# Pseudo-inverse on TensorE: the second product written two quadrants further on, and the two products of a step issued in turn

### What is the reference?

```python
def moore_penrose_inverse(a, iters=6):
    a_abs = jnp.abs(a)
    col = a_abs.sum(axis=-1)
    row = a_abs.sum(axis=-2)
    z = jnp.swapaxes(a, -1, -2) / (jnp.max(col) * jnp.max(row))
    I = jnp.eye(a.shape[-1])
    for _ in range(iters):
        az = a @ z
        z = 0.25 * z @ (13 * I - az @ (15 * I - az @ (7 * I - az)))
    return z
...
attn2_inv = moore_penrose_inverse(attn2)
out = attn1 @ attn2_inv @ (attn3 @ v)
```

### What was edited?

The second product of a problem no longer goes to the quadrant from which its operands are read, but to the quadrant two further on, `quad((q + 2) % 4)`. ACT stores `V` quadrant by quadrant, so the four problems of a group exchange quadrants in pairs in each iteration; after six iterations they are back. The second products now use the pieces (0,2), (1,3), (2,0), (3,1), the first products the same as before. And in the steps that hold both products, the eight groups are gone through once: four matmuls of the first product, four of the second, and so on. The semaphore for the first product (`PV_mm`) is raised with the last of its matmuls, four matmuls before the end of the step; before, it was raised in the step's middle. Number, shape and operands of the matmuls stay as they are, and DVE, ACT, POOL and SP keep their instructions.

```diff
+            def first_of(c, n, q):
+                g = GC * c + n
+                return mm(bank[c % 2][quad(q), 64 * n:64 * n + 64], V[quad(q), g, 0, :], V[quad(q), g],
+                          start=True, stop=True)
+
+            def second_of(c, n, q, last):
+
+                g, w = GC * c + n, M * last
+                return mm(bank[2 + c % 2][quad((q + 2) % 4), 64 * n + w:64 * n + 64], Q[quad(q), g, :],
+                          MM[quad(q), g, 1 if last else 0:2, :], start=True, stop=True)
...
-            def second_product(c, last):
-
-                for g in range(GC * c, GC * c + GC):
+            def second_product(c):
+
+                for n in range(GC):
                     for q in range(4):
-                        i = mm(bank[2 + c % 2][quad(q), 64 * (g % GC) + M * last:64 * (g % GC) + 64],
-                               Q[quad(q), g, :], MM[quad(q), g, 1 if last else 0:2, :], start=True, stop=True)
+                        i = second_of(c, n, q, True)
                 i.then_inc(QM_mm, 1)
+
+            def both_products(c, d, last):
+
+                for n in range(GC):
+                    for q in range(4):
+                        i = first_of(c, n, q)
+                    for q in range(4):
+                        j = second_of(d, n, q, last)
+                i.then_inc(PV_mm, 1)
+                j.then_inc(QM_mm, 1)
 
             first_product(0)
             first_product(1)
@@ -631,20 +650,19 @@
                 for n in range(CH):
                     pe.wait_ge(V_ready, CH * r + (n - 1))
                     pe.wait_ge(MQ_ready, 2).then_inc(MQ_ready, -2)
-                    first_product((n + 2) % CH)
-                    second_product(n, False)
+                    both_products((n + 2) % CH, n, False)
             for n in range(CH):
                 k = steps - CH + n
                 pe.wait_ge(MQ_ready, 2).then_inc(MQ_ready, -2)
                 if n < 2:
                     pe.wait_ge(V_ready, k + 3)
-                    first_product(n + 2)
+                    both_products(n + 2, n, True)
                 else:
                     if n == 2:
                         pe.wait_ge(R_ready, B)
                     convolution(4 * (n - 2))
                     pe.wait_ge(V_ready, k + 3)
-                second_product(n, True)
+                    second_product(n)
```

More of the change, by code:

```diff
@@ L610, in _ @@
             pe.wait_ge(A1_ready, B)
+            def first_of(c, n, q):
[6 more added lines that the diff above has]
+                          MM[quad(q), g, 1 if last else 0:2, :], start=True, stop=True)
             def first_product(c):
-                for g in range(GC * c, GC * c + GC):
+                for n in range(GC):
                     for q in range(4):
-                        i = mm(bank[c % 2][quad(q), 64 * (g % GC):64 * (g % GC) + 64], V[quad(q), g, 0, :],
-                               V[quad(q), g], start=True, stop=True)
+                        i = first_of(c, n, q)
                 i.then_inc(PV_mm, 1)
-            def second_product(c, last):
-                for g in range(GC * c, GC * c + GC):
+            def second_product(c):
+                for n in range(GC):
                     for q in range(4):
-                        i = mm(bank[2 + c % 2][quad(q), 64 * (g % GC) + M * last:64 * (g % GC) + 64],
-                               Q[quad(q), g, :], MM[quad(q), g, 1 if last else 0:2, :], start=True, stop=True)
+                        i = second_of(c, n, q, True)
                 i.then_inc(QM_mm, 1)
+            def both_products(c, d, last):
+                for n in range(GC):
+                    for q in range(4):
+                        i = first_of(c, n, q)
+                    for q in range(4):
+                        j = second_of(d, n, q, last)
+                i.then_inc(PV_mm, 1)
+                j.then_inc(QM_mm, 1)
             first_product(0)
```

### What did one profiled run look like?

One profiled execution on the slowest core, in us unless ns is written; L12 is line 12 of the kernel. 1 busy time (PEld: TensorE's weight loads), 2 busy tenths in 40 slices (PEclk: granted clock), 3 DMA queues, 4 the chain that ended last, 5 costly groups with the idle time before them and its releaser, 6 DMA issues. The chain is left out here.

```text
span 221.8 us, 11179 instructions
## 1 busy us (share of the span) xinstructions
PE 188.8 (85%) x4923; PEld 164.7 (74%) x4923; DVE 132.2 (60%) x393; ACT 94.7 (43%) x253; POOL 73.9 (33%) x153
## 2 busy tenths in 40 slices
PE   1999879999999755999998899999998709999930
PEld 1978757776656645999998779999895409999920
DVE  0435995999882543667775326153689502788880
ACT  2426844688775221333332147242422523666600
POOL 5360005564670000000000009411018610499984
PEclk9999996999999999999999999999999995999995
DMA  5959300000000000000000000009911142010000
GB/s 208 337 153 313 116 0 0 9 0 3 3 0 3 3 6 6 0 0 0 0 0 4 6 0 3 3 9 347 286 17 36 44 130 72 0 38 33 25 4 5
DMA packets 12499, 12.32 MB, mean 56 GB/s; under 512 B 902, under 2 KB 9633, under 8 KB 12467
## 3 DMA queue, kind: packets, MB, share of 16 engines
q1 hardware_dynamic: 11731, 10.81, 15.8%
q0 software_dynamic: 736, 1.06, 1.4%
HBM read 9.79 MB, written 2.53 MB: 56 GB/s over the span
## 5 line engine op out<-in xcount | busy, mean ns | idle before, releaser
L616 PE MATMUL banks<-V 32*32 32x64 f32 x1536 | 27.3, 215 | 8.4 <-issue 7.2
L616 PEld LDWEIGHTS banks<-V 32*32 32x32 f32 x1536 | 23.6, 105 | 10.1 <-issue 10.1
L914 ACT ACTIVATE V<-banks 128x512 f32<-128x512 f32 x20 | 11.9, 597 | 34.4 <-PE banks L624 34.4
L1108 DVE SCALAR_TENSOR_TENSOR MM<-V,banks 128x512 f32<-128x512 f32 x20 | 13.7, 687 | 19.6 <-PE banks L616 19.6
L624 PE MATMUL banks<-MM,WT 32*32 32x64 f32 (+1 forms) x1536 | 25.1, 211 | 0.0
L346 POOL MEMSET WT<- 128x1950 f32 x1 | 1.7, 1735 | 66.4 <-PE banks L624 66.4
L624 PEld LDWEIGHTS banks<-MM,WT 32*32 32x32 f32 x1536 | 22.6, 105 | 0.7 <-issue 0.7
L977 ACT ACTIVATE GG<-banks,b1T 128x128 f32<-128x128 f32 x60 | 17.2, 369 | 11.4 <-PE banks L802 11.4
L802 PE MATMUL banks<-qkl,GG 128*128 128x128 f32 x120 | 17.4, 294 | 1.0 <-DVE GG L1315 1.0
L802 PEld LDWEIGHTS banks<-qkl,GG 128*128 128x128 f32 x120 | 16.2, 211 | 1.6 <-ACT qkl L969 1.6
L816 PE MATMUL banks<-E,GG 128*128 x120 | 16.4, 285 | 0.0
(11 more groups left out here) (218 smaller groups left out, 417.0 us busy)
## 6 DMA issues: line engine op xcount, KB each, us to landing
w1s<-in_L_ffn_w SPq DMA_DIRECT2D x1, 2048.0 KB, 10.9
wqkv<-in_L_attn_w_qkv SPq DMA_DIRECT2D x3, 512.0 KB, 5.3
Tt<-padded_taps SPq DMA_DIRECT2D x1, 1024.0 KB, 5.8
sorted_tokens<-WT SPq DMA_DIRECT2D x1, 975.0 KB, 9.7
WT<-sorted_tokens SPq DMA_DIRECT2D x1, 585.0 KB, 4.8
x_sb<-in_x SPq DMA_DIRECT2D x1, 512.0 KB, 3.9
wfc<-in_L_attn_w_fc SPq DMA_DIRECT2D x1, 512.0 KB, 6.8
A<-in_L_ffn_b SPq DMA_DIRECT2D x1, 512.0 KB, 7.4
```

Source lines behind the costliest of these rows:

```text
L616: i = mm(bank[c % 2][quad(q), 64 * (g % GC):64 * (g % GC) + 64], V[quad(q), g, 0, :], V[quad(q), g], start=True, stop=True)
L914: nc.scalar.mul(V[:, GC * c:GC * c + GC], ps, 0.25).then_inc(V_ready, 1)
L1108: v.scalar_tensor_tensor(out=MM[:, g].rearrange("p g w m -> p (g w m)"), in0=V[:, g].rearrange("p g w m -> p (g w m)"), scalar=ROOT, in1=b ...
```

### What were the times without the change?

| what | us |
|---|---|
| median of 3 runs | 222.99 |
| the three runs | 221.39, 222.99, 223.48 |
| the profiled execution, its own time | 223.56 |
| its span, first to last instruction | 221.8 |
| pseudo-inverse on PE, first product 0 to the transposes of line 655 | 72.97 to 132.95 |
| PE, DVE, ACT busy over the span | 188.8, 132.2, 94.7 |

### What happened to the run time?

Change in run time: -3.7%.

| what, in us | before | after |
|---|---|---|
| median of 4 runs | 223.24 | 215.2 |
| the four runs | 221.39, 222.99, 223.48, 226.15 | 214.52, 214.65, 215.75, 220.31 |
| the profiled execution, its span | 223.56, 221.8 | 214.65, 212.9 |
| start of the pseudo-inverse on PE | 72.97 | 72.02 |
| its start to the entry of the loop | 2.32 | 2.31 |

The ratio is 0.9626, 95% interval 0.9558 to 0.9695; it leaves out the last run of each row, which was disturbed. The kernel became 3.7% faster. In the two profiled executions the pseudo-inverse accounts for 6.6 of the 8.9 us; the 0.95 us ahead of it and 1.31 behind it are looked at in the first experiment.

What follows compares the result with a forecast made beforehand. PE's matmuls bound the pseudo-inverse, late code the loop's first round. Rounds two to five -9.35 and +0.4, first round -0.5, behind the loop -0.4: together -9.85 us, so 213.1 us from the median 222.99; range 209.5 to 217.5.

Steps and rivals of the forecast that it cites:

- Eight pieces side by side: Loop steps on PE: eight array pieces run at once, 9.0 ns a pass, a step 1.15 us (0.90 to 1.25).
- The rival that the change does not do what it says: Loop: passes in one row group take turns or PE looks ahead too little; step stays 1.79 us, time 223; chance 0.09.
- The pieces overlap only in part: Rival, loop: over 10 ns a pass PE stays the bound; 216.8 us at 11 ns, 221.2 at 13; chance 0.08.
- The rule on weight loads: Rival, both products: loads wait for passes in their row group; eight passes 171 ns instead of 111, 239 us; chance 0.05.
- `PV_mm` later, the ring: Loop, PE over `MM` and `Q` back to PE: later signal costs nothing, 2.45 us fits in two periods, 2.56.
- the -0.5: End of the loop's first round: code arrives as before, the 105 passes behind it take 0.95 instead of 1.46 us.
- -0.4: Behind the loop: hole keeps its place, 108 passes of the second step take 0.97 instead of 1.35 us.
- DVE becomes the bound of the loop: Loop: at every pass time considered, a PE step stays under DVE's 1.28 us, which becomes the period.
- 16 x 1.28 + 0.4 us for rounds two to five: Loop's steady rounds: 20.5 us for 16 steps instead of 29.85, -9.35, with +0.4 for the jumps back.
- the upper bound, 9.8 ns or 1.25 us: Loop steps: slowest pass time in the forecast, from the 32-column passes; with the full jump 214.4 us.
- DVE's pace to hide part of the jump: Loop's jump back costs PE 0.4 us; the 0.13 us PE has to spare in a step hides part.
- the signs named ahead: Profile afterwards, steady rounds: 5.1 to 5.4 us, PE pauses ending with `Q`, DVE at 1.28 us a step without waits.

Runs made afterwards that it cites:

- the first experiment, run 1: The kernel before, unchanged, profiled a second time: 222.0 us.
- run 2: Changed kernel with the second product back on its own diagonal quadrant, the alternating order kept: ratio 0.996 to the kernel before.
- run 3: Changed kernel with the other quadrants kept, but the first product issued whole, then the second: 221.96 us beside 224.85, ratio 0.9845.
- run 9: Changed kernel once more, no edit: 216.73 us in the profiled execution, 215.21 in the best, beside 222.25.
- run 10: Changed kernel with the loop's wait for `V` moved from PE to DVE: 217.74 us, ratio 0.9785.
- run 4: Changed kernel with both products moving 32 columns instead of 64, stored inverse zeroed: 214.59 us.
- run 5: Changed kernel with second products of two groups made one of 128 columns, 96 passes a step instead of 128, stored inverse zeroed: 215.29 us.
- run 8: Changed kernel with the first four convolution pairs moved ahead of the loop: 219.1 us, ratio 0.9744.
- run 7: Changed kernel with the first four convolution pairs moved right behind the loop's exit: 219.0 us beside 224.03, ratio 0.9788.

### Why was the prediction right, and where it was off?

The forecast time was 213.1 us, the range 209.5 to 217.5; 215.2 was measured. The pieces of the array ran as forecast, but the bound behind them was another, and one term of the sum came out too large.

- **Eight pieces side by side: right, and shown.** The passes of a steady step went from 1.79 us to 1.25; without the other quadrants they stay at 1.78 (run 2), without the turn a step takes 1.54 or more (run 3). At a step's start all eight pieces work at once: the first eight passes start within 0.05 us (97.63 to 97.68), and a piece needs 55.7 ns for one. Over the whole step 55.7 / 9.8 = 5.7 pieces' worth is had. The rival that the change does not do what it says fell. *The pieces overlap only in part* did not fall whole: its condition, over 10 ns a pass, did not come, but its consequence did, PE stays the bound, and its price for 11 ns (24.2 us for rounds two to five, 216.8 in all) is nearer to the measured 23.22 and 215.2 than the forecast's 20.9 and 213.1.
- **The rule on weight loads: contradicted.** The Trainium skill's page "TensorE: Matmul & The Clock Gate", Part 3, The mechanism, has a sentence that lets a load overlap running matmuls only in another row group. Here both products use all four row groups, and eight passes with their loads take 78 ns (8 x 9.8), under the 111 of before; by that rule they would have taken more. The trace does not agree with it.
- **`PV_mm` later, the ring: right.** Run 2 has the later signal at no cost, and PE shows no wait for DVE in the loop of the changed kernel.
- **Code of the first round: right in that its arrival sets the time, wrong by the -0.5.** Two executions of each kernel lie at 13.84 to 14.70 us, in no order. What a late piece of code leaves PE to do is shorter, but holes are longer in turn (2.40 and 1.87 us instead of 1.35 and 1.74), and some of the passes run at half the clock.
- **Behind the loop: the number came by luck.** -0.4 was forecast, -0.45 measured, and the hole kept its place, with 108 passes behind it as before. But those passes saved 0.22 us and not 0.38, and the rest came from the passes ahead of the hole, for which the sum had nothing. Nor is the -0.45 clear of the spread: 13.82 and 13.58 us (run 1) before, 13.37 and 13.81 (run 9) after.
- **The step that failed: "DVE becomes the bound of the loop", so 16 x 1.28 + 0.4 us for rounds two to five.** It gave -8.95; -6.63 was measured. I had held that it matters little which value a pass has, since all gave steps under 1.28. But the passes came in at the upper bound, 9.8 ns or 1.25 us, and a step is more than its passes. Before, passes went on starting while PE's sequencer prepared the next step (the 512 of a round 13.9 ns apart throughout); now none starts for 0.15 us ahead of a step with a register operation (97.48 to 97.63), and what stands between two steps is paid for. That the queue has run empty there is a reading of these starts. The prices: 0.1 us for the register operation ahead of steps three and four (run 10 takes it away from the fourth), and at the jump 0.47 us more than the 1.27 of a bare step (0.37 without its register operation, run 10). The forecast had counted on DVE's pace to hide part of the jump, and had no term for the register. Per round: 4 x 1.27 + 0.1 + 0.1 + 0.47 = 5.75, as measured, against the 5.22 forecast; four rounds make 2.1 us. The first round after the low clock adds 0.4 (6.16), and the last, which has no jump, gives back 0.2 (5.54): 2.3 in all, which is the difference. Of the signs named ahead, the rounds of 5.1 to 5.4 us and the pause that ends with `Q` did not appear, and DVE's unbroken 1.28 is there in one step of four.
- **Total.** The mechanism gave 6.6 to 6.9 us where 9.85 was forecast; that the time came within 1% of the forecast is partly luck, owed to the 2.3 us by which the two profiled executions differ elsewhere.

**Open:** why 128 passes take 9.8 ns each when the first twenty of a step take 8.0. Runs 4 and 5 show that the number of passes and their columns both count (8.5 ns at half the columns; 1.12 us with a quarter of the passes gone). In both widths no pass starts for some 50 ns behind the first 32 (51 in the changed kernel, 45 in run 4), and then the pace of 16.7 ns for two appears. A pace that half the columns leave as it is points to the supply of instructions and not to the array, but no run changes the supply alone.

### What carries over to other kernels?

Small matmuls can be spread over more pieces of the array by writing results to other column groups, but passes for free pieces must lie close behind each other in program order, and one half of it without the other brings nothing (the order, run 2) or some 40% of the gain (the quadrants, run 3). When the work between two steps shrinks, look at what was hidden beside it on the same engine (register operations, the loop's jump), not only at the next engine. Work moved over a hole that comes from late code covers it in one place (the first round of run 8) and moves or lengthens it in another (behind the loop in runs 7 and 8); in the paired run's first round less code went with less time.

### What did the runs show of the hardware that was not expected?

- Code for PE comes in 16 KB packets, 3.3 to 4.1 us apart in the first round (73.00, 77.06, 80.39, 84.17, 87.99 us), and the first one behind the loop is asked for 1.1 us after the exit (113.11; in run 9 it is 1.5).
- Around PE's waits for code the clock fell in some runs. The page of the changed kernel has, in 40 slices of the span, in tenths of full speed:

```profile
PEclk9999999999999995599999999999999966999985
```

From 79.88 to 90.12 us it was at half, 1.2 instead of 2.4 GHz, after holes of 0.63 and 2.40 us and through the next of 1.87; passes of 0.21 us took 0.31, and the step at the second round's start took 1.68 us instead of 1.27. The kernel before kept 1.00 with holes of 1.35 to 1.74, or, in run 1, fell only from 80.14 to 83.55. Runs 7 and 8 show the same behind the loop; run 9 does not, where a hole of 2.14 us (to 117.18) left the clock at 1.00. No run takes the holes alone away from the first round, so that they are the cause where it fell is read from the order of events only, and not shown.
- A register operation on PE between two steps costs 0.1 us (1.37 against 1.27) and a loop's jump nearly 0.4 more than that (1.74, and 1.64 without its register operation; the changed kernel and run 10); before, the whole jump had cost 0.4 and the register operations of the other steps nothing that could be seen.
